# A selective scan: part of the C product moved to GpSimd, small sums moved into PSUM

**Profiler page.** The page is one execution under the profiler, slowest core; times in us unless marked ns, Lnnn a source line. Parts: engine busy times, 40 slices in busy tenths (PEclk is TensorE's granted clock), DMA queues, the critical chain, the costliest instruction groups (busy, mean ns, idle before and its releaser), DMA issues. The chain is left out here.

```text
span 8666.2 us, 143878 instructions
## 1 busy us (share of the span) xinstructions
PE 6823.5 (79%) x41584; PEld 2536.8 (29%) x41584; DVE 7066.6 (82%) x6838; ACT 5093.4 (59%) x7567; POOL 3680.1 (42%) x1881
## 2 busy tenths in 40 slices
PE   7977777777777777777655488989898988989777
PEld 2322222222222222222222122222222222222344
DVE  2129999999999999999855587878787877878688
ACT  2335555555555555555544277777777777777522
POOL 0018888888888888988800000000000000000166
PEclk9989999999999999999977699999999999999999
DMA  3234444444444444444555410100101010100122
GB/s 103 74 137 161 168 168 168 162 164 169 168 167 159 167 169 167 166 161 167 186 166 181 135 32 21 30 28 24 30 24 31 19 36 17 33 26 27 37 68 68
DMA packets 405260, 906.67 MB, mean 105 GB/s; under 512 B 71866, under 2 KB 173114, under 8 KB 404554
## 3 DMA queue, kind: packets, MB, share of 16 engines
q1 hardware_dynamic: 404828, 900.88, 31.0%
HBM read 747.68 MB, written 152.99 MB: 104 GB/s over the span
## 5 line engine op out<-in xcount | busy, mean ns | idle before, releaser
L1555 DVE TENSOR_REDUCE at_top<-at_ring 128x2 f32<-128x1024 f32 (+2 forms) x2384 | 2609.4, 1129 | 448.0 <-PE at_ring L1374 233.8
L1500 ACT ACTIVATE at_weights<-at_ring,d 128x1024 f32<-128x1024 f32 (+3 forms) x2304 | 2341.7, 1041 | 731.6 <-PE at_ring L1397 455.7
L733 POOL TENSOR_TENSOR ss_drive<-ss_b_sb,ss_dx 128x1024 f32<-128x1024 f32 x1028 | 2409.7, 2356 | 406.8 <-DVE ss_h L827 361.8
L827 DVE TENSOR_TENSOR_SCAN ss_h<-ss_ps_decay,ss_carry,ss_drive 128x1024 f32<-128x1024 f32 x1025 | 2403.9, 2345 | 64.8 <-POOL ss_drive L733 60.1
L654 ACT ACTIVATE ss_ps_decay<-ss_delta,d 128x512 f32 (+1 forms) x2053 | 1399.5, 682 | 1376.7 <-DVE ss_h L827 1376.7
L539 PE MATMUL ss_ps_y<-ss_hc,c 128*128 128x512 f32 x4104 | 1993.0, 606 | 137.1 <-POOL ss_bc L782 137.1
L1548 POOL TENSOR_TENSOR at_o_out<-at_o_sb,at_inverse 128x512 f32<-128x512 f32 x64 | 81.3, 1271 | 3746.4 <-DMA at_inverse<-shares 3746.4
L1446 PE MATMUL at_ps_o<-at_weights,at_v_sb 128*32 128x256 f32 (+2 forms) x16896 | 1388.2, 401 | 14.1 <-ACT at_weights L1500 12.5
L836 DVE TENSOR_TENSOR ss_hc<-ss_h,ss_ps_c 128x1024 f32<-128x1024 f32 x1025 | 1252.2, 1222 | 86.8 <-PE ss_ps_c L529 48.9
L529 PE MATMUL ss_ps_c<-ss_bc,c 96*128 (+1 forms) x2052 | 636.2, 392 | 782.2 <-DVE ss_hc L836 761.6
L1384 PE MATMUL at_ring<-at_k_sb,at_q_sb 48*128 48x512 f16 (+3 forms) x4768 | 912.2, 381 | 274.6 <-ACT at_weights L1500 151.8
(11 more groups left out here) (195 smaller groups left out, 6218.2 us busy)
## 6 DMA issues: line engine op xcount, KB each, us to landing
ss_b_sb<-b_rows SPq DMA_DIRECT2D x1032, 512.0 KB, 3.7
cb_y<-scan_out SPq DMA_DIRECT2D x20, 2048.0 KB, 10.8
ss_x_in<-scan_in SPq DMA_DIRECT2D x66, 512.0 KB, 5.6
scan_in<-cf_dir SPq DMA_DIRECT2D x16, 2048.0 KB, 6.9
scan_out<-ss_y_sb SPq DMA_DIRECT2D x64, 512.0 KB, 5.7
ex_att<-attended SPq DMA_DIRECT2D x68, 256.0 KB, 2.8
at_v_sb<-values SPq DMA_DIRECT2D x65, 256.0 KB, 2.7
values<-cb_v_sb SPq DMA_DIRECT2D x64, 256.0 KB, 2.2
```

Source lines behind the costliest of these rows:

```text
L733: nc.gpsimd.tensor_tensor(drive[:, n % RING, :], b_sb[:, n % RING, :], dx[:, ds(half(q), STEP)], ALU.mult).then_inc(driven, 1)
L827: nc.vector.tensor_tensor_scan(h[:, n % 2, :], decay_of(n), drive[:, n % RING, :], initial=carry[:, ds(((q % SCAN_CHUNKS + SCAN_CHUNKS - 1 ...
L1500: nc.scalar.activation(weights[:, x % 2, p, :, off:BANK], ring[place][:, :].rearrange("p (e q) -> p e q", q=BANK)[:, :, off:BANK], ACT.Exp ...
L1555: nc.vector.reduce_max(top[:, :, p, t, kk], ring[slot][:, :].rearrange("p (e q) -> p e q", q=BANK)[:, :, 0:width], AX.X).then_inc(maxed, 1)
```

**Old kernel.**

- time, median of 3: 8666.65 us (8665.13 to 8688.66)
- the profiled execution: time / span: 8668.27 / 8666.2 us
- granted TensorE clock, mean: 0.949 of full speed
- busy over the span: PE, DVE, ACT, POOL: 79%, 82%, 59%, 42%
- busy in 1000 to 2000 us: PE, DVE, ACT, POOL: 754, 975, 585, 886 us
- DMA share in 1000 to 2000 us: 0.47

**Computes.**

```python
x_dbl = jnp.einsum('bkdl,kcd->bkcl', xs, x_proj_w)
dts = jnp.einsum('bkrl,kdr->bkdl', x_dbl[:, :, :DT_RANK], dt_w) + dt_b[None, :, :, None]
Bs = x_dbl[:, :, DT_RANK:DT_RANK + D_STATE]
Cs = x_dbl[:, :, DT_RANK + D_STATE:]
delta = jax.nn.softplus(dts)
def step(h, inp):
    d, u, b, c = inp
    dA = jnp.exp(d[..., None] * A)
    h = dA * h + (d * u)[..., None] * b[:, :, None, :]
    y = jnp.sum(h * c[:, :, None, :], axis=-1)
    return (h, y)
```

**Patch.** VectorE multiplies columns 0 to 799 of each state by the C row in PSUM, GpSimd columns 800 to 1023 by a row of C that a DMA spreads into SBUF. For that the rows of C are stored beside those of B. The scan of state m, and the last sum of state m in TensorE's order, wait for GpSimd's products (of m-2 and of m). The softplus terms (log, positive part, rest) are added in PSUM by fp32 matmuls with the identity, and ScalarE copies the result out as delta. The remainders of the split of B and C are formed in PSUM too, by bf16 matmuls of the negated parts. GpSimd keeps the rest term and dx. The steps of the preparation are set anew, and the semaphores are released at the end of two stages behind a barrier.

```diff
+POOL_SHARE = 224
-        DT, SIZE, BC, RAW, SMALL, PLUS, ONE, LOG = (1, 3), (2, 4), (5, 7), (6, 8), 5, 6, 7, 8
-        REST_E, MAIN, DELTA, HI, REST, DX, MID, SPLIT, SKIP = 8, 9, 10, 9, 11, 12, 12, 14, 13
+        DT, SIZE, SMALL, LOG, PLUS, ONE, REST_E = (1, 2), (2, 3), 5, 6, 8, 9, 10
+        BC, RAW, HI_OUT, MID, MID_OUT, SPLIT = (3, 6), (4, 7), (4, 7), (5, 8), (5, 8), (6, 9)
+        DELTA, DELTA_COPY, DX, SKIP = (9, 11), (11, 12), 13, 14
+        DVE_SHARE = STEP - POOL_SHARE
...
-                sp.dma_start(b_rows[q % 2], raw[0:STATES, :]).then_inc(b_stored, 16)
+                sp.dma_start(b_rows[q % 2], raw[0:2 * STATES, :]).then_inc(b_stored, 16)
...
+            def load_c(n, q):
+                sp.dma_start(c_sb[:, n % RING, :], b_rows[q % 2, STATES + n, DVE_SHARE:STEP].unsqueeze(0).to_broadcast([P, POOL_SHARE])
+                             ).then_inc(c_loaded[n % RING], 16)
...
+            def prep_rest(q, i):
+                pe.wait_ge(raw_done, q * HALVES + i + 1)
+                pe.wait_ge(hi_done, q * HALVES + i + 1)
+                nc.tensor.matmul(ps_prep[0:96, :], ident16, hi[:, bank(i)], start=False, stop=False,
+                                 skip_group_check=True).then_inc(rest_done, 1)
...
+            def sum_logs(q, i):
+                if i == 0:
+                    pe.wait_ge(bc_split, (q + 1) * HALVES)
+                else:
+                    pe.wait_ge(delta_done, q * HALVES + i)
+                pe.wait_ge(log_done, q + 1)
+                nc.tensor.matmul(ps_prep[:, :], ident, log1[:, bank(i)], start=True, stop=False)
+                nc.tensor.matmul(ps_prep[:, :], ident, pos[:, bank(i)], start=False, stop=False)
+
+            def sum_rest_e(q, i):
+                pe.wait_ge(rest_e_done, q + 1)
+                nc.tensor.matmul(ps_prep[:, :], ident, rest_e[:, bank(i)], start=False, stop=True).then_inc(delta_summed, 1)
...
-            def sum_state(n, i):
+            def sum_state(n, m, i):
+                if i == HALVES - 1:
+                    pe.wait_ge(share_done, m + 1)
                 nc.tensor.matmul(ps_y[:, bank(i)], ident, hc[:, n % 2, bank(i)], start=False, stop=(n == STATES - 1)).then_inc(summed, 1)
...
+                    if s in DELTA:
+                        sum_logs(j + 1, DELTA.index(s))
+                    if s == REST_E:
+                        sum_rest_e(j + 1, 0)
+                    if s == DELTA[1]:
+                        sum_rest_e(j + 1, 1)
...
+            def prep_delta(q, i, j=None):
...
+                act.wait_ge(delta_summed, summed_due)
+                nc.scalar.activation(delta[:, ds(half(q) + i * BANK, BANK)], ps_prep[:, :], ACT.Copy).then_inc(delta_done, 1)
...
+            def share(n, m, turn, first=False):
...
+                if not first:
+                    pool.wait_ge(summed, summed_due)
+                pool.wait_ge(scanned, scanned_due)
+                pool.wait_ge(c_loaded[n % RING], loaded_due)
+                nc.gpsimd.tensor_tensor(hc[:, n % 2, DVE_SHARE:STEP], h[:, n % 2, DVE_SHARE:STEP], c_sb[:, n % RING, :],
+                                        ALU.mult).then_inc(share_done, 1)
...
                 for s in range(1, STATES + 1):
                     u = s + DRIVE_AHEAD
+                    if s == DX:
+                        prep_dx(j + 1, j)
                     if u == STATES:
                         pool.wait_ge(dx_done, j + 2)
+                    if s > 1:
+                        share(s - 1, m0 + s - 1, j * (STATES // RING) + (s - 1) // RING)
...
                     drives(u % STATES, j * (STATES // RING) + u // RING, j + u // STATES)
                     if s == REST_E:
                         prep_rest_e(j + 1)
-                    if s == MAIN:
-                        prep_main(j + 1)
-                    if s == REST:
-                        prep_rest(j + 1)
-                    if s == DELTA:
-                        prep_delta(j + 1, j)
-                    if s == DX:
-                        prep_dx(j + 1, j)
-                    if s == SPLIT:
-                        prep_split(j + 1, j)
+                share(0, m0 + STATES, (j + 1) * (STATES // RING))
...
-                nc.vector.tensor_tensor(hc[:, n % 2, :], h[:, n % 2, :], ps_c[:, :], ALU.mult).then_inc(multiplied, 1)
+                nc.vector.tensor_tensor(hc[:, n % 2, 0:DVE_SHARE], h[:, n % 2, 0:DVE_SHARE], ps_c[:, 0:DVE_SHARE], ALU.mult).then_inc(multiplied, 1)
...
                     dve.wait_ge(multiplied, m - 1)
+                    dve.wait_ge(share_done, m - 1)
                     scan(n, m, q)
```

More of the change, by code:

```diff
@@ L104, in prepare @@
         sb = lambda name, shape, dt=F32: ctx.enter_context(nc.sbuf_tensor(name, shape, dt))
-        sem = lambda name: ctx.enter_context(nc.semaphore(name))
+        sem = lambda name: nc.alloc_semaphore(name=name)
         hi = sb("pre_hi", [P, EXPERTS * P], BF16)
@@ L189, in _ @@
                                            op0=ALU.mult, op1=ALU.mult)
+    nc.clear_and_free_semaphores([loaded, products, exp_done, chain])
+    nc.all_engine_barrier()
 X_PARTS = [(slice(t, t + 4), slice(t * P, (t + 4) * P)) for t in range(0, TILES, 4)]
@@ L415, in state_scan, with sem @@
         pb = lambda name, n=STEP: ctx.enter_context(nc.psum_tensor("ss_" + name, [P, n], F32))
-        sem = lambda name: ctx.enter_context(nc.semaphore("ss_" + name))
+        held = []
+        def sem(name):
+            held.append(nc.alloc_semaphore(name="ss_" + name))
+            return held[-1]
         x_in = sb("x_in", [P, 2 * STEP])
@@ L419, in state_scan @@
         mag, pos, small, log1 = (sb(n, [P, STEP]) for n in ("mag", "pos", "small", "log1"))
-        plus, one, rest_e, main = (sb(n, [P, STEP]) for n in ("plus", "one", "rest_e", "main"))
+        plus, one, rest_e = (sb(n, [P, STEP]) for n in ("plus", "one", "rest_e"))
         hi, mid = sb("hi", [96, STEP], BF16), sb("mid", [96, STEP], BF16)
-        raw, rest = sb("raw", [96, STEP]), sb("rest", [96, STEP])
+        raw = sb("raw", [96, STEP])
         delta, dx = sb("delta", [P, 2 * STEP]), sb("dx", [P, 2 * STEP])
@@ L425, in state_scan @@
         b_sb, drive = (sb(n, [P, RING, STEP]) for n in ("b_sb", "drive"))
+        c_sb = sb("c_sb", [P, RING, POOL_SHARE])
         h, hc = sb("h", [P, 2, STEP]), sb("hc", [P, 2, STEP])
@@ L434, in state_scan @@
         exp_small, plus_done, one_done, log_done = (sem(n) for n in ("exp_small", "plus_done", "one_done", "log_done"))
-        rest_e_done, main_done, delta_done, dx_done = (sem(n) for n in ("rest_e_done", "main_done", "delta_done", "dx_done"))
-        bc_done, raw_done, hi_done, rest_done, mid_done, bc_split = (sem(n) for n in ("bc_done", "raw_done", "hi_done", "rest_done", "mid_done", "bc_split"))
+        rest_e_done, delta_summed, delta_done, dx_done = (sem(n) for n in ("rest_e_done", "delta_summed", "delta_done", "dx_done"))
+        bc_done, raw_done, hi_done, rest_done = (sem(n) for n in ("bc_done", "raw_done", "hi_done", "rest_done"))
+        mid_done, rest2_done, bc_split, share_done = (sem(n) for n in ("mid_done", "rest2_done", "bc_split", "share_done"))
+        c_loaded = [sem(f"c_loaded{i}") for i in range(RING)]
         decayed, driven, scanned, carried = (sem(n) for n in ("decayed", "driven", "scanned", "carried"))
@@ L477, in _ @@
                 load_b(u, u // RING, 0)
+                if u < RING:
+                    load_c(u, 0)
             with sp.Fori(0, ALL_CHUNKS) as j:
@@ L490, in _ @@
                     u = s + B_AHEAD
-                    driven_due = worked_out(sp, m0 + u - RING + 1)
+                    driven_due, share_due = worked_out(sp, m0 + u - RING + 1), worked_out(sp, m0 + s)
                     if s == FIRST_ROW:
@@ L496, in _ @@
                     load_b(u % STATES, j * (STATES // RING) + u // RING, j + u // STATES)
+                    v = s + RING - 1
+                    sp.wait_ge(share_done, share_due)
+                    sp.wait_ge(b_stored, 16)
+                    load_c(v % STATES, j + v // STATES)
                 sp.wait_ge(y_done, (j + 1) * HALVES)
@@ L504, in _ @@
                 sp.wait_ge(b_loaded[i], 16 * (ALL_CHUNKS * STATES + B_AHEAD + 1) // RING)
+                sp.wait_ge(c_loaded[i], 16 * (ALL_CHUNKS * STATES + RING) // RING)
         @block.tensor
@@ L508, in _ @@
             ident = CONSTANTS.of(c, "ident")
-            select = CONSTANTS16.of(c16, "select", 96)
+            select, ident16 = CONSTANTS16.of(c16, "select", 96), CONSTANTS16.of(c16, "ident", 96)[:, 0:96]
             def prep_dt(q, i):
@@ L514, in prep_dt @@
                     pe.wait_ge(x_loaded, q * 16 + 16)
-                    pe.wait_ge(raw_done, q * HALVES)
+                    pe.wait_ge(delta_done, q * HALVES)
                 else:
@@ L523, in prep_bc, with prep_rest2 @@
                 else:
-                    pe.wait_ge(raw_done, q * HALVES + i)
```

(114 more changed lines are left out.)

**Predicted.** VectorE was taken to set the scan stage's pace, 57.1 us a chunk. 64 x (4.0 gained - 2.2 stall) = 115 us, less a few us for barriers, gave 8555 us; range 8430 (no stall) to 8650 us.

**After the run.** New time over old: 1.0097, so slower.

The changed kernel takes 8755.38 us (median of 4 runs, 8750.94 to 8760.2) against 8666.38 us: ratio 1.0097, 95% interval 1.0079 to 1.0114. It is slower by 89 us.

A forecast was written before the change was run, and what follows sets the result against it.

The forecast's parts named there:

- I take 0.25 a state, 4.0 us a chunk, all on the path: VectorE's multiply in the scan stage: dropping 224 of 1024 columns saves at most 0.27 us a state, period near 3.27 us.
- should still just fit: ScalarE's decay of 0.69 us, starting as the multiply starts, was to fit under a multiply of about 0.95 us.
- I expect a new stall of 2.2 us in each chunk: Scan 14, due about 4.2 us after scan 12, waits for state 12's share, ending near 6.4, behind dx.
- It has next to no slack: GpSimd in the scan stage: about 53 us of work a chunk under a 53 us path.
- 8430 (no stall): Lower end of the forecast range for the whole kernel, 8430 us, if the new stall in each chunk does not arise.
- a few us: Whole kernel: unspecified small cost of barriers, taken off the forecast gain of 115 us.

**Why the prediction was wrong.**

**The cause.** The kernel became slower, 8755.4 against 8666.4 us, because in each of the 64 chunks the scan of state 14 stood still for 3.4 us, 218.6 us in all. It waited for GpSimd's product of state 12 (its share of the columns), which stood in GpSimd's order behind dx, the product of delta and the input; and dx waited 2.7 us for a delta that TensorE's sums now deliver late. The multiply on VectorE did get shorter, but that won only 2.3 us a chunk where 4.0 were forecast. With only GpSimd's order changed, so that the products of states 12 and 13 come ahead of dx and the drives (dx times a row of B) slip back, the kernel took 8541 us; with dx made independent of delta instead, 8542 us. Both are 213 to 214 us below the changed kernel, nearly the whole 218.6 us of the stall. With the products of GpSimd taken out and the sums left in, it took 8632 us, so the sums alone do not make the loss.

The forecast was 8555 us: 4.0 us gained in each chunk by the shorter multiply, a new stall of 2.2 us, net 115 us faster. The mechanism was the right one, down to the state; both terms were mis-sized, in the same direction. Of the 200 us between forecast and result the pace accounts for about 107 (64 x 1.67) and the stall for about 77 (64 x 1.2); the rest lies mostly outside the scan.

**"I take 0.25 a state, 4.0 us a chunk, all on the path" failed.** The multiply did fall by 0.234 us (1222 to 988 ns), but the distance between scans fell only from 3.52 to 3.37 us: 0.145 us a state, 2.3 us a chunk. The forecast said that ScalarE's decay "should still just fit". It doesn't: in the trace of the changed kernel the decay starts 0.10 us after the scan's end (2003.61 + 2.35 to 2006.06), takes 0.69, and the next scan starts 0.23 us after it ends (2006.75 to 2006.98). The loop of scan, decay and next scan is 2.35 + 0.10 + 0.69 + 0.23 = 3.37 us, and a multiply below 1.09 us is hidden under it. With GpSimd given 128 columns instead of 224, the multiply took 1087 ns and scans stood 3.38 us apart: 0.1 us more of multiply cost 0.01 us a state, and the kernel took 8743 us, no more than with 224.

**"I expect a new stall of 2.2 us in each chunk" was short by 1.2 us.** Counted from the end of scan 12 (2029.57): TensorE's sum was forecast to end at 2.8 us and did (2032.35, 2.78). From there on the forecast had the durations but put the handovers at nothing. ScalarE's copy started 0.21 us after the sum and ended at 3.59, not 3.4; dx started 0.34 us after it; the share started 0.32 us after dx, as a wait for dx stands between them; it ended at 7.25, not 6.4; and scan 14 started another 0.55 us later, at 7.80. The four handovers come to 1.42 us. The slower pace had moved the time when that scan was due from 4.2 to 4.39, so it lost 3.41 us by this count, 3.40 in the record.

**"It has next to no slack" was said of GpSimd and was not used.** The forecast put its work at about 53 us a chunk. With its order changed GpSimd was busy for 942 of 1000 us, 51.8 us in a chunk of 55.0, and that fits. Two terms of it were a little off and partly cancel: a share takes 0.66 us and not 0.72, and the two operations of the split that GpSimd loses had taken 2.13 us each and not 2.36. The order decided, not the sum of its work.

**Missed: what the sums give.** Without GpSimd's last step of the split, TensorE no longer waits up to 2.2 us for it at the end of a chunk, and VectorE no longer waits for TensorE: 37 us, measured with GpSimd's products taken out. In the changed kernel other short waits took about as much.

**The lower end of the range.** "8430 (no stall)" does not follow from the sum: 64 x 4.0 us off 8667 is 8411 us, and only "a few us" were set aside for barriers. With the stall gone by a change of GpSimd's order the kernel took 8541 us; most of what was missing from 8430 is the pace, 1.67 us in each of 64 chunks.

**The sum, by the chunk.** Sixteen undisturbed states are 56.3 us before (16 x 3.516) and 54.0 after (16 x 3.372). Before, 1.0 us of other waits made it 57.3. After, the 3.4 us stall and 0.9 of other waits made it 58.3. The rest lies outside the scan: in the two profiled executions 12 us before the first scan, and some 16 us behind the last one, which no run here explains and which may be chance.

**What to carry to other kernels.**

When a second engine takes over part of a product, list for each of its results who needs it and when, and put results with a near due time ahead of work that may wait for a slow producer: GpSimd worked in order here, so a result inherited every wait in front of it. Before shortening an instruction that sets the pace, add up the next loop with its handovers; here 0.09 us of the 0.234 us cut were worth nothing because scan, decay, scan took 3.37 us by itself. Count handovers by the trace (0.05 to 0.55 us here), not as zero: four in a row made 1.4 of the 3.4 us of the stall.

**What the runs showed of the hardware.**

The wait of another engine had a price on TensorE. In the stalled chunk of the changed kernel TensorE stood idle for 3.23 us, waiting for GpSimd's product of state 12; after that its granted clock was 0.50 for about 6 us, and two matmul records of 512 columns in fp32 that take 1.02 us together took 2.08. Windows of that chunk (us from and to, length, busy us and counts of PE, PEld, DVE, ACT, POOL, then granted clock, DMA share, GB/s):

```profile
2033.00:2036.90 3.90, 0.67 (x3) 0.03 (x1) 0.97 (x1) 1.44 (x4) 3.08 (x3) 0.94 0.49 90
2036.90:2039.00 2.10, 2.10 (x3) 0.78 (x4) 1.63 (x1) 0.00 (x0) 2.10 (x1) 0.50 0.00 0
2039.00:2041.00 2.00, 2.00 (x4) 1.01 (x3) 1.83 (x3) 1.18 (x3) 2.00 (x3) 0.50 0.33 102
2041.00:2043.00 2.00, 2.00 (x3) 0.49 (x2) 2.00 (x1) 0.45 (x2) 2.00 (x3) 0.50 0.63 206
2043.00:2045.00 2.00, 2.00 (x7) 1.07 (x6) 1.34 (x3) 1.39 (x3) 2.00 (x2) 0.94 0.80 278
2045.00:2047.00 2.00, 2.00 (x7) 0.81 (x7) 2.00 (x1) 0.60 (x1) 2.00 (x2) 1.00 0.70 181
```

The two levels are 1.2 and 2.4 GHz, as the Trainium skill has them ("TensorE: Matmul & The Clock Gate", Part 1: The HAM clock gate); the trace agrees with their ratio, with 0.50 and 1.00 granted. In this kernel it mattered little: the multiply waited for TensorE for 10.2 us in the whole run, and for 48.9 us in the kernel before. It mattered when only the products of states 12 and 13 were put ahead of dx (8705.8 us), where the slow TensorE added 1.79 us to a stall of 1.48.

A product of GpSimd reached two engines at different times: by the records, TensorE started 0.05 us after the end of the share (2036.82 to 2036.87), VectorE 0.55 us after it (2037.37). Why VectorE was that much later is not settled; that its own instructions between this wait and the scan take the time was not tried.
